# A gated delta-rule recurrence on eight cores: narrower spreading products, two operations moved to other blocks, idle products added, outputs summed in one reduction

**Profile.** The page is one execution under the profiler, slowest core; times in us unless marked ns, Lnnn a source line. Parts: engine busy times, 40 slices in busy tenths (PEclk is TensorE's granted clock), DMA queues, the critical chain, the costliest instruction groups (busy, mean ns, idle before and its releaser), DMA issues.

```text
span 774.6 us, 13253 instructions; the slowest of 8 cores (761.5 to 774.6 us)
## 1 busy us (share of the span) xinstructions
PE 645.9 (83%) x4414; PEld 396.6 (51%) x4414; DVE 479.4 (62%) x1233; ACT 322.6 (42%) x870; POOL 283.3 (37%) x553
## 2 busy tenths in 40 slices
PE   2899847898888998889988887879767689789997
PEld 0333324566655676566766665426355344545333
DVE  6499217777777777787777777453659605565111
ACT  0476713453445534455345442333541475161221
POOL 7011144645656455565465553105006060100000
PEclk9999967999989988889888897898867999989999
DMA  3122421112221122201122010524100000253420
GB/s 85 34 62 62 127 67 36 44 35 58 57 52 30 35 57 58 56 27 49 41 58 58 26 32 2 151 100 184 68 1 1 1 12 2 81 224 123 171 74 7
DMA packets 23906, 47.41 MB, mean 61 GB/s; under 512 B 8176, under 2 KB 19056, under 8 KB 21536
## 3 DMA queue, kind: packets, MB, share of 16 engines
q1 hardware_dynamic: 23840, 46.57, 20.3%
HBM read 30.70 MB, written 6.42 MB: 48 GB/s over the span
## 4 chain that ended last, share of the span: by engine, by line
PE 51%; DVE 18%; POOL 12%; issue 9%; ACT 6%; DMA 1%; SPq 1%; POOLq 0%; DVEq 0%; ACTq 0%
PE PS L1266 7%; PE PS L1187 5%; PE PS L1240 4%; DVE scratch L1803 4%; PE PS L1694 4%; PE PS L1301 3%; PE PS L1205 3%; PE PS L1215 3%; PE PS L1582 2%; DVE scratch L2071 2%; PE PS L1439 2%; PE PS L1673 2%; PE PS L1627 2%; PE PS L1484 1%; POOL scratch L690 1%
## 5 line engine op out<-in xcount | busy, mean ns | idle before, releaser
L1205 PE MATMUL PS<-scratch 32*32 32x64 f32 (+1 forms) x1024 | 52.9, 281 | 35.9 <-DVE scratch L1862 35.7
L1852 DVE TENSOR_TENSOR scratch<-scratch 128x128 f32<-128x128 f32 x128 | 57.8, 452 | 27.9 <-POOL scratch L699 13.7
L865 ACT ACTIVATE scratch<-PS 128x256 f32<-128x256 f32 x79 | 30.9, 392 | 102.5 <-PE PS L1215 102.4
L1266 PE MATMUL PS<-ident 128*128 128x128 f32 x376 | 64.7, 329 | 0.0
L1240 PEld LDWEIGHTS PS<-scratch 128*128 128x128 f32 x316 | 50.0, 221 | 27.0 <-ACT scratch L865 19.9
L1842 DVE TENSOR_TENSOR scratch<-PS,scratch 128x64 f32<-128x64 f32 x127 | 34.2, 269 | 47.6 <-PE PS L1205 46.6
L1152 PE MATMUL PS<-xT,scratch 128*128 128x512 f32 x128 | 60.5, 625 | 2.1 <-ACT betaT L802 2.1
L1266 PEld LDWEIGHTS PS<-ident 128*128 128x128 f32 x376 | 61.2, 246 | 0.0
L1240 PE MATMUL PS<-scratch 128*128 128x64 f32 x316 | 54.0, 301 | 8.3 <-ACT scratch L865 8.3
L625 POOL TENSOR_TENSOR scratch<-scratch 128x64 f32<-128x64 f32 (+3 forms) x63 | 32.7, 520 | 66.3 <-PE PS L1275 45.0
L1803 DVE SCALAR_TENSOR_TENSOR scratch<-PS,cw,scratch 128x511 f32<-128x511 f32 (+2 forms) x72 | 48.4, 741 | 13.4 <-ACT scratch L823 13.1
(11 more groups left out here) (288 smaller groups left out, 1427.2 us busy)
## 6 DMA issues: line engine op xcount, KB each, us to landing
scratch<-w_gate_up SPq DMA_DIRECT2D x10, 1024.0 KB, 8.4
scratch<-scratch SPq DMA_DIRECT2D x48, 192.0 KB, 3.0
gram_mem<-scratch SPq DMA_DIRECT2D x16, 384.0 KB
scratch<-w_qkva SPq DMA_DIRECT2D x32, 128.0 KB, 2.1
kept<-w_gate_up SPq DMA_DIRECT2D x4, 1024.0 KB, 6.5
scratch<-gram_mem SPq DMA_DIRECT2D x128, 12.0 KB
scratch<-w_down SPq DMA_DIRECT2D x10, 128.0 KB, 7.3
kept<-w_o SPq DMA_DIRECT2D x1, 1024.0 KB, 9.5
```

The costliest lines, as they stand in the source:

```text
L1205: ins = nc.tensor.matmul(PS[at_q, bank, 0:n * 2 * NP].rearrange("p (c g h) -> p g c h", g=GN, h=HG), WF[at_q, m % RING3, :], rows[at_q, :, ...
L1266: nc.tensor.matmul(PS[:, bank, 2 * P:3 * P], ident[:, :], ident[:, :], start=True, stop=True)
L1852: me.did(nc.vector.tensor_tensor(out=X, in0=TB[:, o % 2, 0, :, i * NP:(i + 1) * NP].rearrange("p (t s) h -> p h t s", t=C), in1=r[:, u, mi ...
```

**Old kernel.**

| what | value |
|---|---|
| time before, median of 3 runs (lowest to highest) | 773.88 us (773.72 to 773.96) |
| profiled execution, own time / span of its slowest core | 776.39 us / 774.6 us |
| spans of the 8 cores | 761.5 to 774.6 us |
| PE busy | 645.9 us (83%) |
| DVE busy | 479.4 us (62%) |
| POOL busy | 283.3 us (37%) |
| ACT busy | 322.6 us (42%) |
| mean granted TensorE clock, slowest core | 0.891 |

**Computes.**

```python
def step(S, ins):
    qt, kt, vt, at, bt = ins
    err = jnp.einsum('bhvk,bhk->bhv', S, kt) - vt
    Sn = at[..., None] * S - bt[..., None, None] * err[..., None] * kt[:, :, None, :]
    ot = jnp.einsum('bhvk,bhk->bhv', Sn, qt)
    return (Sn, ot)
S0 = jnp.zeros((B, H, DV, DK), x.dtype)
_, oT = jax.lax.scan(step, S0, (tm(q), tm(k), tm(v), tm(a), tm(beta)))
```

**Change tried.**

`dots` leaves out, in product q, the columns of the first q + 1 token positions of a block. `decays_since` for the next chunk moves on GpSimd from block 5 to block 3, the scan on VectorE from block 4 to block 2. TensorE gets four idle products in block 5, after `slow_effects`. The two halves of the right side, which stood in a buffer RKQ of their own, now stand in columns 1 and 3 of R (7 wide instead of 5), so that one reduction over five columns writes the outputs into VO in block 1 of the next half; before, a reduction over four columns (block 1) and an addition of the right side (block 2) did so.

```diff
@@ -171,6 +171,7 @@
         FF = cut(2 * HALF_NB * NP * C).rearrange("p (u c) -> p u c", u=2)
         product = [cut(4 * UN), cut(2 * UN), cut(2 * UN)]
         at[0] = max(at[0], projections_end)
+        RW = 7
         pick = cut((C - 1) * P).rearrange("p (q c) -> p q c", q=C - 1)
         GM = cut(RING3 * GN * AHEAD * 2 * HG).rearrange("p (u g c) -> p u g c", u=RING3, g=GN)
         GR = cut(RING3 * NB * GCOLS).rearrange("p (u b c) -> p u b c", u=RING3, b=NB)
@@ -182,11 +183,9 @@
         PW = cut(2 * C * HALF_NB * NP).rearrange("p (u t j h) -> p u t j h", u=2, t=C, j=HALF_NB)
         whole_pair = cut(2 * HALF_NB * NP).rearrange("p (u j h) -> p u j h", u=2, j=HALF_NB)
         half_since = cut(HALF_NB * NP).rearrange("p (b h) -> p b h", b=HALF_NB)
-        RKQ = cut(2 * 2 * HALF_NB * NP * C).rearrange("p (u y c) -> p u y c", u=2, y=2)
         r = cut(2 * HALF_NB * NP * C).rearrange("p (u n t) -> p u n t", u=2, t=C)
-        R = cut(2 * HALF_NB * NP * C * 5).rearrange("p (u n t c) -> p u n t c", u=2, t=C, c=5)
+        R = cut(2 * HALF_NB * NP * C * RW).rearrange("p (u n t c) -> p u n t c", u=2, t=C, c=RW)
         X = cut(NP * C * C).rearrange("p (h t s) -> p h t s", h=NP, t=C)
-        ysum = cut(HALF_NB * NP * C)
         later_part = cut(2 * NP * C).rearrange("p (y h t) -> p y h t", y=2, h=NP)
         W = cut(2 * NP * CH).rearrange("p (u h s) -> p u h s", u=2, h=NP)
         WF = cut(RING3 * NP * C).rearrange("p (u c) -> p u c", u=RING3)
@@ -653,16 +652,17 @@
 
                 wait(pool, outputs_ready, c - 1)
                 if c < 3:
-                    nc.gpsimd.memset(RKQ[:, c % 2, 1], 0.0)
-                    nc.gpsimd.tensor_scalar(four(RKQ[:, c % 2, 0]), values_of(c), -1.0, None, ALU.mult).then_inc(right_side_ready, 1)
+                    nc.gpsimd.memset(R[:, c % 2, :, :, 3], 0.0)
+                    nc.gpsimd.tensor_scalar(R[:, c % 2, :, :, 1].rearrange("p (b h) t -> p b h t", b=HALF_NB), values_of(c), -1.0, None, ALU.mult).then_inc(right_side_ready, 1)
                     return
                 b0 = HALF_NB if c % 2 == 0 else 0
                 wait(pool, state_read_kept, 2 * ((c - 1) // 2))
                 me.settle()
-                me.did(nc.gpsimd.tensor_tensor(out=RKQ[:, c % 2], in0=Z[:, :, b0:b0 + HALF_NB].rearrange("p y b h t -> p y (b h t)"),
+                me.did(nc.gpsimd.tensor_tensor(out=R[:, c % 2, :, :, 1:4:2].rearrange("p n t y -> p y (n t)"), in0=Z[:, :, b0:b0 + HALF_NB].rearrange("p y b h t -> p y (b h t)"),
                                                in1=FF[:, c % 2].unsqueeze(1).to_broadcast([P, 2, HALF_NB * NP * C]), op=ALU.mult))
                 me.settle()
-                nc.gpsimd.tensor_tensor(out=four(RKQ[:, c % 2, 0]), in0=four(RKQ[:, c % 2, 0]), in1=values_of(c),
+                side = R[:, c % 2, :, :, 1].rearrange("p (b h) t -> p b h t", b=HALF_NB)
+                nc.gpsimd.tensor_tensor(out=side, in0=side, in1=values_of(c),
                                         op=ALU.subtract).then_inc(right_side_ready, 1)
 
             def inverse(o, part):
@@ -721,7 +721,7 @@
                         products(o + 1)
                 if i == 2:
                     right_side(2 * o + 1)
-                if i == 5 and 0 < o < NCH - 1:
+                if i == 3 and 0 < o < NCH - 1:
                     decays_since(2 * o + 2)
                 if i in (4, 5) and o + 1 < NCH:
                     inverse(o + 1, i - 4)
@@ -1185,8 +1185,8 @@
                 wait(pe, state_kept, HG * (o - 1))
                 for q in range(first, end):
                     ins = nc.tensor.matmul(
-                        PS[:, 5 + q, :].rearrange("p (n c) -> p n c", c=C * 2 * HG), pick[:, q],
-                        GR[:, o % RING3].rearrange("p b (g c) -> p (b g) c", g=GN)[:, :, 0:C * 2 * HG], start=True, stop=True)
+                        PS[:, 5 + q, :].rearrange("p (n c) -> p n c", c=C * 2 * HG)[:, :, (q + 1) * 2 * HG:], pick[:, q],
+                        GR[:, o % RING3].rearrange("p b (g c) -> p (b g) c", g=GN)[:, :, (q + 1) * 2 * HG:C * 2 * HG], start=True, stop=True)
                 if end == C - 1:
                     ins.then_inc(dots_ready, 1)
 
@@ -1387,6 +1387,8 @@
                     if o + 2 < NCH:
                         gram(o + 2, 1)
                     slow_effects(HALF_NB * o + 3)
+                    wait(pe, even_effects_read, HALF_NB * o + 2)
+                    keep_busy(HALF_NB * o % 2)
                 if i == 6 and o < NCH - 1:
                     turn_keys(o)
                     if o > 0:
@@ -1815,14 +1817,6 @@
                 nc.vector.tensor_tensor_scan(since[:, o % RING3].rearrange("p h b -> p (h b)"), whole[:, o % 2].rearrange("p h b -> p (h b)"),
                                              fresh, 0.0, ALU.mult, ALU.add).then_inc(since_ready, 1)
 
-            def by_block(x, b):
-
-                return x.rearrange("p (b h t) -> p b h t", b=HALF_NB, h=NP)[:, b]
-
-            def sides(m, y):
-
-                return by_block(RKQ[:, m // HALF_NB % 2, y], m % HALF_NB)
-
             def effects(bank, t0):
 
                 return PS[:, bank, 0:2 * C * 2 * NP].rearrange("p (t y h) -> p y h t", y=2, h=NP)[:, :, :, t0:t0 + C]
@@ -1839,14 +1833,14 @@
                     else:
                         dve.wait_ge(odd_effects_ready, m // 2 + 1)
                         eff = effects(ODD_BANK, 0)
-                    me.did(nc.vector.tensor_tensor(out=R[:, u, mine, :, 0:2].rearrange("p h t y -> p y h t"), in0=eff,
+                    me.did(nc.vector.tensor_tensor(out=R[:, u, mine, :, 0:3:2].rearrange("p h t y -> p y h t"), in0=eff,
                                                    in1=before.unsqueeze(1).to_broadcast([P, 2, NP, C]), op=ALU.mult))
                 wait(dve, right_side_ready, m // HALF_NB + 1)
                 if m > 0:
                     me.settle()
-                    me.did(nc.vector.tensor_tensor(out=r[:, u, mine], in0=R[:, u, mine, :, 0], in1=sides(m, 0), op=ALU.add))
+                    me.did(nc.vector.tensor_tensor(out=r[:, u, mine], in0=R[:, u, mine, :, 0], in1=R[:, u, mine, :, 1], op=ALU.add))
                 else:
-                    me.did(nc.vector.tensor_copy(r[:, u, mine], sides(m, 0)))
+                    me.did(nc.vector.tensor_copy(r[:, u, mine], R[:, u, mine, :, 1]))
                 wait(dve, tables_ready, o + 1)
                 me.settle()
                 me.did(nc.vector.tensor_tensor(
@@ -1867,7 +1861,8 @@
                                         in1=PW[:, m // NB % 2, :, m % NB // 2].rearrange("p t h -> p h t").unsqueeze(1)
                                         .to_broadcast([P, 2, NP, C]), op=ALU.mult).then_inc(even_effects_read, 1)
                 dve.wait_ge(even_effects_read, m // 2)
-                both = RKQ[:, m // HALF_NB % 2].rearrange("p y (b h t) -> p y b h t", b=HALF_NB, h=NP)[:, :, (m + 1) % HALF_NB]
+                n0 = (m + 1) % HALF_NB * NP
+                both = R[:, m // HALF_NB % 2, n0:n0 + NP, :, 1:4:2].rearrange("p h t y -> p y h t")
                 me.did(nc.vector.tensor_tensor(out=both, in0=both, in1=later_part, op=ALU.add))
 
             def outputs(c, part):
@@ -1876,22 +1871,18 @@
                 me.settle()
                 if part == 0:
                     me.did(nc.vector.tensor_tensor(
-                        out=R[:, u, :, 1:C, 2:C + 1],
+                        out=R[:, u, :, 1:C, 4:RW],
                         in0=TB[:, c // 2 % 2, 1, C:C * C, n0:n0 + HALF_NB * NP].rearrange("p (t s) n -> p n t s", s=C)[:, :, :, 0:C - 1],
                         in1=r[:, u, :, 0:C - 1].unsqueeze(2).to_broadcast([P, HALF_NB * NP, C - 1, C - 1]), op=ALU.mult))
                 if part == 1:
-                    me.did(nc.vector.tensor_reduce(ysum, R[:, u, :, :, 1:C + 1].rearrange("p n t c -> p (n t) c"), AX_X, ALU.add))
-                if part == 2:
-                    side = RKQ[:, u, 1].rearrange("p (b h t) -> p b h t", b=HALF_NB, h=NP)
-                    total = ysum.rearrange("p (b h t) -> p b h t", b=HALF_NB, h=NP)
+                    parts = R[:, u, :, :, 2:RW].rearrange("p (b h) t c -> p b h t c", b=HALF_NB)
                     t0 = HALF_NB * C * c - 1
                     if c == 0:
-                        nc.vector.tensor_tensor(out=VO[:, :, 0:C - 1], in0=total[:, 0, :, 1:C], in1=side[:, 0, :, 1:C], op=ALU.add)
+                        nc.vector.tensor_reduce(VO[:, :, 0:C - 1], parts[:, 0, :, 1:C], AX_X, ALU.add)
                         dst, b0 = VO[:, :, C - 1:t0 + HALF_NB * C], 1
                     else:
                         dst, b0 = VO[:, :, t0:t0 + HALF_NB * C], 0
-                    nc.vector.tensor_tensor(out=dst.rearrange("p h (b t) -> p b h t", t=C), in0=total[:, b0:], in1=side[:, b0:],
-                                            op=ALU.add).then_inc(outputs_ready, 1)
+                    nc.vector.tensor_reduce(dst.rearrange("p h (b t) -> p b h t", t=C), parts[:, b0:], AX_X, ALU.add).then_inc(outputs_ready, 1)
 
```

(5 more changed lines are left out.)

**After the run.** The changed kernel takes 733.14 us (median of 8 runs, 731.54 to 734.76), the kernel before 774.02 us beside it.

The account below looks back on a forecast made before the run. The recurrence was taken to bound the kernel, VectorE and TensorE waiting for each other in every block. 0.6 + 0.8 + 0.9 = 2.3 us a chunk, about 13 times, some 28 us, gave 746 us, between 737 and 759 us.

Parts of the forecast that it names:

- Narrower spreading: Block 3: spreading products keep 384 of 1,024 columns, about 1.1 us of TensorE goes, VectorE becomes the limit; 0.6 us gained.
- GpSimd's queue: Blocks 4 to 6: the decay product leaves the work ahead of the rescaling that lets TensorE turn the errors; 0.8 us gained.
- the gain of the scan's move: Block 5: held up about 0.55 us by the scan; new idle products and wider output reduction take most of that back.
- The clock: Block 5 into the next chunk: TensorE staying at 2.4 GHz gains a further 0.9 us, until VectorE's own chain binds.
- The idle products fill that gap: Block 5: idle products fill TensorE's 1.11 us of idle time, after which it had run at 1.2 GHz.
- the half clock last into the next chunk: From just after block 5's idle time TensorE ran at 0.50 into the next chunk; VectorE waited 1.28 us at block 0.
- The number of chunks: Recurrence: 2.3 us saved about 13 times, less a little for first and last chunks and slower strided reads; some 28 us.
- The way to end slower: Block 3: shortened spreading idles TensorE, the clock falls there and stays at half longer; about 780 us, chance of slower 0.04.

**Why the prediction missed, and where the 41 us came from.**

The prediction said that the kernel would be faster, and named three gains in a chunk: narrower spreading, a shorter queue on GpSimd, and TensorE's clock. All three came, but the term of the clock was too small, and the reason given for it was wrong. The kernel went from 774.02 to 733.14 us, and a middle chunk of the recurrence from 23.89 to 20.93 us.

**The main cause.** TensorE now keeps 2.4 GHz through the chunk (1.27 us of 2.95 us), and the shorter queue on GpSimd, which also helps to hold that clock, lets TensorE's turning of the errors come earlier (1.04 us). In the second half of a chunk TensorE may turn the errors only after GpSimd has inverted the next chunk's tables and rescaled the errors; the change took the decay product out of that queue, and the scan that it reads moved ahead of it. The chunks in which the clock stayed at 1.00 (2.4 GHz) let the parts be told apart:

| step, medians of chunks | chunk, us | gain, us |
|---|---|---|
| old kernel, clock fell | 23.89 | |
| old kernel, clock at 1.00 | 22.62 | 1.27 |
| scan and decay product moved | 21.58 | 1.04 |
| narrower spreading and the one output reduction added | 21.03 | 0.55 |
| idle products of block 5 added: the changed kernel | 20.94 | 0.09 |

What holds the clock shows in the number of middle chunks, of 104 on eight cores, in which it fell: 94 in the old kernel, 42 with the two moves alone, 35 with everything but the idle products (9 of them on one core), 2 with the whole change. With the idle products alone it still fell in 96, and with only the decay product put back in 77. So the two moves bring the largest share, and the idle products close most of what is left: no single part does it. On average the two moves alone took a chunk from 23.96 to 22.50 us, about half of the gain, and putting the decay product back alone cost 1.96 us a chunk, 0.9 us at a clock of 1.00 and the rest as clock.

**Narrower spreading: 0.6 us forecast.** Blocks 2 and 3 together shrank by 0.56 us, and TensorE had become faster than VectorE in block 3, as forecast. (The four spreading products that it read in block 3 are two, each recorded twice; its count of 384 of 1,024 columns is right.) With all columns put back alone a chunk took 1.03 us more; the other 0.5 us came in blocks 4 to 6, which the prediction did not look at for this part, and only in a kernel that has the idle products.

**GpSimd's queue: 0.8 us forecast.** The rescaling starts 0.73 us earlier, 7.81 us after block 4's start and not 8.54 us. The decay product found its gap in block 3. The two moves alone gave 1.04 us at a clock of 1.00, as they also bring VectorE to block 7 earlier. That the gain of the scan's move would be mostly given back in block 5 held only in part: block 4 won 0.72 us and block 5 lost 0.28 us.

**The clock: 0.9 us forecast. This is the term that was mis-sized.** From GpSimd's rescaling to block 0 it took 4.14 us before and 2.47 us after: 1.67 us. The prediction capped the gain where VectorE's own chain of block 7 would bind. In the old kernel itself, where the clock stayed at 1.00, that cap lay at 1.27 us: rescaling to block 0 took 2.87 us, and TensorE then waited 0.30 us for VectorE. The other 0.40 us came because the change moves the cap: the output addition of 0.51 us had stood between blocks 6 and 7, and the scan of 0.85 us before block 5. VectorE reached block 7 1.26 us earlier relative to block 4 (7.39 us instead of 8.65 us), and in the changed kernel VectorE waits 0.17 us for TensorE at block 0. With 0.56, 0.73 and 1.67 us the sum is 2.96 us, where 2.3 us were forecast.

**The reason given for the clock was wrong.** "The idle products fill that gap", the 1.11 us before block 5's products, was to keep the clock. Added alone they shrank that wait to 0.18 us, and the clock still fell, after the waits of blocks 6 and 7 (0.82 and 0.90 us) instead; the chunk went from 23.80 to 23.73 us on average, less than cores differ. Taken out of the changed kernel they cost 0.45 us a chunk. TensorE's waits in blocks 5 to 7 together (those above 0.25 us) tell more than that one gap: with 3.13 us, in the old kernel's chunks at 1.00, the clock mostly fell, with 1.32 us (0.44 and 0.88 us) in the changed kernel it hardly did. But their sum is not the whole rule, as with 2.02 to 2.07 us the clock fell in 96 of 104 chunks with the idle products alone, in 42 with the two moves alone and in 35 with everything but the idle products. Near the edge the same waits were followed by 1.2 GHz in one chunk and by 2.4 GHz in the next. (The prediction also had the half clock last into the next chunk; in the chunk that it read it ended 0.07 us before block 0's scaling.) Which property of the waits decides is not shown.

**The number of chunks.** The prediction counted 13 and took a little off for the first and last. The count was sound, the deduction was not: on the slowest cores the recurrence gave 38.9 us, 13 middle chunks 37.8 us of it (23.96 less 21.05 us each), the rest 1.1 us.

**The way to end slower,** the clock falling in block 3 because the shorter products leave TensorE idle, did not come about: TensorE does wait 0.57 us there, but in every chunk compared, blocks 2 and 3 of the changed kernel kept their lengths of 2.87 and 2.49 us.

What stays open: which waits decide whether the clock falls, and why it holds in one chunk and falls in the next after the same ones; why the full spreading costs 0.5 us more beside the idle products, and how the scan in block 4 would do in a kernel in which nothing in GpSimd's queue waits for it. The single output reduction was not run alone; without the idle products and at a clock of 1.00 it and the narrower spreading together gave no more than blocks 2 and 3 gained.

**What to carry to other kernels.**

Where engines hand work to and fro, look for work in a queue ahead of the step that releases another engine and move it to a place where its engine idles anyway; two moved lines gave about half of 41 us here. Check what the moved operation reads: its producer must move with it, or the queue stands still at the new place (3.72 us in block 3 here). When a term is capped by "until the other engine binds", work out that engine's time in the changed kernel, not in the old one. And before estimating what a clock is worth, look through all cores of the old trace for periods in which it did not fall: ten such chunks stood there and priced it at 1.27 us, where 0.9 us was forecast.

**What the runs showed of the hardware.**

- TensorE's clock fell after short waits, and not each time. With the decay product back in block 5, after two waits of 0.83 and 1.40 us with work between them, the granted clock went to 0.50 in nine of 13 chunks of a core and stayed at 1.00 in the other four. That fall made a chunk 1.5 us longer (21.83 to 23.36 us), all of it in block 7 and block 0, whichever way it was split between them.
- Half clock costs nothing where another engine binds: in the old kernel block 6 took 2.97 us at a granted clock of 0.52 and 2.96 us at 1.00. The idle products alone raised the clock over 13 chunks from 0.87 (core 3) to 0.93 (core 1), and the chunks did not become shorter clear of the differences between cores.
- The same scan of 128x72 elements took 0.84 us (median) in block 4 beside GpSimd's inverse and 0.29 us (median) in block 2 with GpSimd idle; put back into block 4 while GpSimd waited for it, it took 0.30 us. By the Trainium skill, page "SBUF — State Buffer", section "Who interferes with whom", a VectorE instruction with two SBUF inputs contends with a GpSimd instruction that reads SBUF; the traces agree for this scan, as the two medians show. In the same way VectorE's table product (128x128), 0.38 us alone, took 0.86 us beside GpSimd's right side in block 7.
